# A fused transformer block with two-part float32r scores, 1024-key maxima, and side work per 512 tokens

## What was changed

It is a rewrite. The scores take two parts of q and k instead of three: the upper part is q with the low 12 bits cleared, the lower the rest, and the four products of width 8 stand on 32 rows, plus rows for the maximum. They are held as float32 and multiplied as float32r. Even and odd heads of a group lie in rows 0 to 63 and 64 to 127 of the operands, and scores alternate with maxima of the other half. A maximum is reduced over all 1024 keys at once from a two-bank tile, of which there are two; the negation comes with it. Everything that ScalarE empties goes through one ring of three banks (scores and side products). Side work is per 512 tokens instead of per 128. V no longer passes through DRAM, and the gates are folded into the output and down weights. The last chunk's feed-forward is cut in halves across VectorE and GpSimd.

```diff
-PARTS = 3
-ROWS = PARTS * PARTS * HD
-SHIFT = 96
-SROWS = SHIFT + 2
-MLEAD = 11
-PLEAD = 12
+HALF = 64
+ROWS = 4 * HD
+MROWS = ROWS + 1
+SHIFT = ROWS + 1
+SROWS = SHIFT + 2
+LEAD = 12
+UPPER = 0xFFFFF000
+ORDER = (0, 2, 1, 3)
...
-        kop = sb("kop", [P, NG, NR, S], BF16)
-        qop = sb("qop", [P, NG, NR, CH], BF16)
-        vop = sb("vop", [P, NG, KT, NR * VW])
+        kop = sb("kop", [P, NH // 2, S])
+        qop = sb("qop", [P, NH // 2, CH])
+        vst = sb("vst", [P, 2, KT, NH, VW])
...
-        st_ps = [psum(f"st{n}") for n in range(2)]
-        mx_ps = [psum(f"mx{n}") for n in range(3)]
-        o_ps = psum("o_ps")
-        a_ps = psum("a_ps")
-        b_ps = psum("b_ps")
+        ring_ps = [psum(f"ring{n}") for n in range(3)]
+        mx_ps = [psum(f"mx{n}", 2 * 512) for n in range(2)]
+        o_ps = psum("o_ps")
...
+        def misc(i, kt, at):
+            c, g = i // NG, i % NG
+            here = (g, kt, at)
+            if kt == 5 and at == 0 and i + 1 < STEPS:
+                return ("nmT", i + 1)
+            if c + 2 < NCH:
+                for key, when in (("pT", (0, 6, 0)), ("k", (0, 7, 0)), ("q", (0, 7, 1)), ("v", (1, 0, 0))):
+                    if here == when:
+                        return (key, c + 2)
+            ...
+                for m, when in enumerate(((3, 6, 1), (3, 7, 0), (3, 7, 1))):
+                    if here == when:
+                        return ("hT", c - 1, m)
...
 # TensorE
+            def free(key):
+                need(pe, s_emp, RN[key] - 2)
+                return bank(key)
+            def mxfree(key):
+                need(pe, s_mxe, MN[key] - 1)
+                return mxbank(key)
-                nc.tensor.matmul(mx_ps[u % 3][:, :], qop[0:SHIFT, slot, head, q * P:(q + 1) * P],
-                                 kop[0:SHIFT, slot, head, half * 512:(half + 1) * 512], start=True, stop=True).then_inc(s_mx, 1)
+                rows = slice(HALF * a, HALF * a + MROWS)
+                last = nc.tensor.matmul(mxbank(("mx", u))[:, half * 512:(half + 1) * 512],
+                                        qop[rows, 2 * g + v, q * P:(q + 1) * P].bitcast(F32R),
+                                        kop[rows, 2 * g + v, half * 512:(half + 1) * 512].bitcast(F32R), start=True, stop=True)
-                nc.tensor.matmul(st_ps[n % 2][:, :], kop[0:SROWS, g, r, kt * P:(kt + 1) * P],
-                                 qop[0:SROWS, g, r, :], start=True, stop=True).then_inc(s_st, 1)
+                at = HALF * (r % 2)
+                nc.tensor.matmul(free(("st", i, kt, idx))[:, :], kop[at:at + SROWS, 2 * g + r // 2, kt * P:(kt + 1) * P].bitcast(F32R),
+                                 qop[at:at + SROWS, 2 * g + r // 2, :].bitcast(F32R), start=True, stop=True).then_inc(s_full, 1)
...
+            for i in range(STEPS):
+                for kt in range(KT):
+                    ahead = 8 * i + kt + LEAD
+                    for idx in range(NR):
+                        scores(i, kt, idx)
+                        if ahead < TK:
+                            mx(2 * ahead + idx // 2, idx % 2)
+                        if idx == 1:
+                            if kt == 2 and i > 0:
+                                n_turn(i - 1)
+                            if misc(i, kt, 0):
+                                others(misc(i, kt, 0))
+                    if kt > 0:
+                        weighted(i, kt - 1)
+                    elif i > 0:
+                        weighted(i - 1, KT - 1)
+                    if misc(i, kt, 1):
+                        others(misc(i, kt, 1))
...
 # VectorE
-                v.tensor_reduce(mpart[:, par, u // 2, u % 2:u % 2 + 1], mx_ps[u % 3][:, :], AX_X, ALU.max).then_inc(s_mxr, 1)
-                v.tensor_tensor(mrow[:, par, :], mpart[:, par, :, 0], mpart[:, par, :, 1], ALU.max).then_inc(s_mrow, 1)
+                v.tensor_reduce(nm[:, j % 2, col:col + 1], mxbank(("mx", u))[:, :], AX_X, ALU.max, negate=True).then_inc(s_mxe, 1)
...
 # ScalarE
+                        nc.scalar.activation(prob[:, kt % 2, ORDER[idx], :], ps[:, :], ACT.Exp, scale=SCALE).then_inc(s_emp, 1)
+                        if idx % 2 == 1 and misc(i, kt, idx // 2):
+                            others(misc(i, kt, idx // 2))
...
 # GpSimd, per chunk of 512 tokens
+            for c in range(NCH):
+                f = c - 1
+                ...
+                if c >= 1:
+                    x_quant(f)
+                    for t in range(QT):
+                        gated(f, t, QT * f + t + 1)
+                    for h in range(2):
+                        h_scaled(h, 2 * f + h + 1, f + 1)
+                    for h in range(2):
+                        h_rounded(f, h, 2 * f + h + 1, 2 * f + h + 1, RN[("hT", f - 1, FT - 1)] + 1 if f > 0 else 0)
```

More of the change, by code:

```diff
@@ L6 @@
 F32 = mybir.dt.float32
-BF16 = mybir.dt.bfloat16
+F32R = mybir.dt.float32r
 U32 = mybir.dt.uint32
@@ L197, in adaln_block @@
[L197 to L206, removed]
@@ L229, in adaln_block @@
[L229 to L236, removed]
-            return {"gate": st_ps[0], "up": st_ps[1], "hq": mx_ps[0], "down": mx_ps[1], "xq": mx_ps[2]}[name]
-        block = ctx.enter_context(nc.Block())
@@ L241, in segments @@
-        def segments(chunk):
-            for c in range(NCH - 3):
-                chunk(c, min(c, 2))
-            yield "between"
-            for c in range(NCH - 3, NCH + 1):
-                chunk(c, c if c >= NCH - 1 else NCH - 3)
-        def has_attention(kind):
-            return kind <= 7
-        def has_p(kind):
-            return kind <= 2
-        def lagging(kind, g, lag):
-            return 4 * kind + g - lag >= 0 and (kind < 8 or 4 * kind + g - lag < NT)
-        def maxima(kind, g, kt):
-            ahead, hg = 1 + (kt + MLEAD - KT) // KT, (kt + MLEAD) % KT
-            return (ahead, hg) if kind < 7 or (kind == 7 and g + ahead < NG) else (None, hg)
@@ new lines, in adaln_block @@
+        RN, MN = {}, {}
+        for key in (("w",), ("pT", 0), ("pT", 1), ("k", 0), ("q", 0), ("k", 1), ("v", 0), ("v", 1), ("q", 1),
+                    ("row", 0), ("row", 1), ("row", 2), ("row", 3)):
+            RN[key] = len(RN)
+        for u in range(2 * LEAD):
+            MN[("mx", u)] = len(MN)
+            if u == 18:
+                RN[("nmT", 0)] = len(RN)
+        for i in range(STEPS):
+            for kt in range(KT):
+                for idx in range(NR):
+                    RN[("st", i, kt, idx)] = len(RN)
+                    if idx % 2 == 1 and 8 * i + kt + LEAD < TK:
+                        MN[("mx", 2 * (8 * i + kt + LEAD) + idx // 2)] = len(MN)
+                    if idx == 1 or idx == 3:
+                        if idx == 1 and kt == 2 and i > 0:
+                            MN[("N", i - 1)] = len(MN)
+                        if misc(i, kt, idx // 2):
+                            RN[misc(i, kt, idx // 2)] = len(RN)
@@ new lines, in adaln_block, with unit @@
+        MN[("N", STEPS - 1)] = len(MN)
+        for key in ([("down", LAST - 1), ("T1", LAST), ("O", LAST), ("T2", LAST, 0), ("T2", LAST, 1)]
+                    + [(k, LAST, t) for t in range(QT) for k in ("gate", "up")]
+                    + [("hT", LAST, h, n) for h in range(2) for n in range(2)]):
+            RN[key] = len(RN)
+        for h in range(2):
+            MN[("down", LAST, h)] = len(MN)
+        def unit(u):
+            j, kap, s = u // 16, u // 2 % 8, u % 2
+            return j, 1 - s, kap // 4, kap % 4
@@ L315, in _, with bank, mxbank @@
+        def bank(key):
+            return ring_ps[RN[key] % 3]
+        def mxbank(key):
+            return mx_ps[MN[key] % 2]
+        block = ctx.enter_context(nc.Block())
         @block.sync
@@ new lines, in _ @@
+            write_parts(0, 0, qparts_d, (s_lod, 2), s_qw)
+            write_parts(1, 1, kparts_d, (s_lod, 3), s_kw)
+            sp.wait_ge(s_fill, 4)
+            sp.wait_ge(s_qw, 32)
+            load_q(0, 0)
+            sp.wait_ge(s_kw, 64)
+            load_k(0, 0)
+            for g in range(1, NG):
+                load_k(g, 0)
+                load_q(g, 0)
+            write_parts(1, 0, qparts_d, (s_lo, 1), s_qw)
+            sp.dma_start(bo_bc[:, :], bo_d.rearrange("(o d) -> o d", o=1).to_broadcast([P, P])).then_inc(s_bo, 16)
@@ new lines, in m_turn @@
+            def m_turn(j):
+                ps = free(("nmT", j))
+                pe.wait_ge(s_nml, j + 1)
+                turn(ps[0:2 * NR * QT, 0:P], nmhl[:, :, :].rearrange("p s n -> p (s n)")).then_inc(s_full, 1)
+            p_turn(0)
+            p_turn(1)
+            p_proj("k", 0, 1)
+            p_proj("q", 0, 0)
+            p_proj("k", 1, 1)
+            p_v(0)
+            p_v(1)
+            p_proj("q", 1, 0)
+            pe.wait_ge(s_cbc, 1)
+            for b in range(B):
+                times(free(("row", b))[:, :], cbc[:, b, :], wmod[:, 2 * P:6 * P]).then_inc(s_full, 1)
@@ new lines, in _, with scores @@
+            pe.wait_ge(s_col, 2)
+            pe.wait_ge(s_fill, 4)
```

(219 more changed lines are left out.)

1565 lines of the change are left out of this document (726 added, 839 removed).

## What the kernel has to compute

```python
# x [4, 1024, 128] float32; 16 heads of width 8; FFN width 352
mod = (silu(c) @ wmod).reshape(4, 6, 1, 128)      # sa, ca, ga, sb, cb, gb per batch
ga, gb = sign(ga) * max(|ga|, 0.25), sign(gb) * max(|gb|, 0.25)
h = layernorm(x) * (1 + ca) + sa
q, k, v = heads(h @ Wq.T), heads(h @ Wk.T + bk), heads(h @ Wv.T)
scores = einsum('bhqd,bhkd->bhqk', q, k) / sqrt(8)
out = einsum('bhqk,bhkd->bhqd', softmax(scores), v)
x = x + ga * (merge(out) @ Wo.T + bo)
h = layernorm(x) * (1 + cb) + sb
# fp4 quantize + dequantize in blocks of 16 ahead of each product
g, u = fp4(h) @ fp4(w_gate).T, fp4(h) @ fp4(w_up).T
x = x + gb * (fp4(silu(g) * u) @ fp4(w_down).T)
```

## Where the time went without the edit

| | before |
|---|---|
| median of 3 runs | 986.43 us (986.39 to 988.01) |
| profiled execution, its own time | 988.63 us |
| span of the profiled execution | 986.8 us |
| PE busy | 913.6 us (93%), 5050 matmuls |
| VectorE busy | 846.9 us (86%), 1938 instructions |
| ScalarE busy | 702.6 us (71%), 1566 instructions |
| GpSimd busy | 366.3 us (37%), 629 instructions |
| granted TensorE clock, mean | 0.960 |

### One profiled run, no edit

One profiled execution on the slowest core, in us unless ns is written; L12 is line 12 of the kernel. 1 busy time (PEld: TensorE's weight loads), 2 busy tenths in 40 slices (PEclk: granted clock), 3 DMA queues, 4 the chain that ended last, 5 costly groups with the idle time before them and its releaser, 6 DMA issues.

```text
span 986.8 us, 15971 instructions
## 1 busy us (share of the span) xinstructions
PE 913.6 (93%) x5050; PEld 330.2 (33%) x5050; DVE 846.9 (86%) x1938; ACT 702.6 (71%) x1566; POOL 366.3 (37%) x629
## 2 busy tenths in 40 slices
PE   5299999999999999999999999999999999999744
PEld 3212222333333333433333333333333333332322
DVE  7799999888998888998999987899989998993385
ACT  3306777777888888888788887677777777778622
POOL 5500000124444444444444443433434433344432
PEclk9858999999999999999999999999999999999976
DMA  2832232323232231323232321212222222200000
GB/s 83 211 101 46 46 84 46 86 49 86 49 89 51 50 76 37 71 50 89 51 89 49 89 52 48 57 37 45 48 48 49 49 49 46 48 7 7 11 14 8
DMA packets 97851, 56.82 MB, mean 58 GB/s; under 512 B 39844, under 2 KB 88424, under 8 KB 97768
## 3 DMA queue, kind: packets, MB, share of 16 engines
q1 hardware_dynamic: 97768, 55.81, 24.2%
HBM read 38.49 MB, written 17.04 MB: 56 GB/s over the span
## 4 chain that ended last, share of the span: by engine, by line
PE 83%; DVE 9%; POOL 2%; ACT 2%; SPq 2%; DMA 1%; issue 1%; POOLq 0%; DVEq 0%; ACTq 0%
PE st L523 26%; PE o_ps L536 25%; PE mx L479 21%; DVE mpart L1008 3%; PE a_ps L436 2%; PE b_ps L592 2%; PE b_ps L626 2%; PE b_ps L650 2%; PE b_ps L436 1%; ACT prob L751 1%; SPq L345 1%; DMA vop<-vones 1%; PE a_ps L610 1%; PE a_ps L469 0%; PE a_ps L468 0%
## 5 line engine op out<-in xcount | busy, mean ns | idle before, releaser
L1008 DVE TENSOR_REDUCE mpart<-mx 128x1 f32<-128x512 f32 x1024 | 666.8, 678 | 81.4 <-PE mx L479 78.4
L751 ACT ACTIVATE prob<-st 128x512 f32<-128x512 f32 x1024 | 555.7, 596 | 164.7 <-PE st L523 162.6
L479 PE MATMUL mx<-kop,qop 96*128 96x512 bf16 x1024 | 399.6, 391 | 18.0 <-DMA vop<-vones 14.2
L523 PE MATMUL st<-qop,kop 98*128 98x512 bf16 x1024 | 393.0, 386 | 7.5 <-ACT prob L751 3.0
L536 PE MATMUL o_ps<-prob,vop 128*9 128x512 f32 x2048 | 268.4, 596 | 0.2 <-ACT osb L678 0.2
L523 PEld LDWEIGHTS st<-qop,kop 98*128 98x128 bf16 x1024 | 98.6, 97 | 357.5 <-ACT prob L751 278.6
L479 PEld LDWEIGHTS mx<-kop,qop 96*128 96x128 bf16 x1024 | 101.1, 99 | 91.6 <-DVE mpart L1008 30.9
L536 PEld LDWEIGHTS o_ps<-prob,vop 128*9 128x9 f32 x2048 | 30.7, 88 | 106.0 <-issue 96.9
L900 POOL TENSOR_TENSOR yg<-y,gate_tab 128x128 f32<-128x128 f32 x32 | 14.8, 464 | 123.8 <-ACT y L678 123.8
L919 POOL TENSOR_TENSOR ars<-ave,negpow 128x1 f32<-128x1 f32 x32 | 18.2, 569 | 102.4 <-DVE ave L1190 102.4
L850 POOL TENSOR_TENSOR prs<-pve,negpow 128x1 f32<-128x1 f32 x32 | 18.0, 564 | 77.7 <-DVE pve L996 77.7
(11 more groups left out here) (169 smaller groups left out, 962.6 us busy)
## 6 DMA issues: line engine op xcount, KB each, us to landing
kop<-kparts SPq DMA_DIRECT2D x96, 192.0 KB
qop<-qparts SPq DMA_DIRECT2D x32, 288.0 KB
qparts<-parts SPq DMA_DIRECT2D x36, 192.0 KB, 3.0
vop<-vones SPq DMA_DIRECT2D x32, 144.0 KB
qparts<-parts SPq DMA_DIRECT2D x6, 384.0 KB, 4.6
kparts<-parts SPq DMA_DIRECT2D x12, 192.0 KB, 2.7
xres<-in_L_attn_x SPq DMA_DIRECT2D x32, 64.0 KB, 1.9
out<-res SPq DMA_DIRECT2D x32, 64.0 KB, 1.6
```

The lines of the kernel that those rows point to most:

```text
L479: nc.tensor.matmul(mx_ps[u % 3][:, :], qop[0:SHIFT, slot, head, q * P:(q + 1) * P], kop[0:SHIFT, slot, head, half * 512:(half + 1) * 512], ...
L523: nc.tensor.matmul(st_ps[n % 2][:, :], kop[0:SROWS, g, r, kt * P:(kt + 1) * P], qop[0:SROWS, g, r, :], start=True, stop=True).then_inc(s_s ...
L751: nc.scalar.activation(prob[:, kt % 2, r, :], st_ps[r % 2][:, :], ACT.Exp, scale=SCALE)\
L1008: v.tensor_reduce(mpart[:, par, u // 2, u % 2:u % 2 + 1], mx_ps[u % 3][:, :], AX_X, ALU.max).then_inc(s_mxr, 1)
```

## Measured

Change in run time: +12.3%.

The changed kernel takes 1110.89 us (median of 4 runs, 1102.66 to 1124.01) against 986.41 us (985.49 to 988.01): a ratio of 1.123, 95% interval 1.117 to 1.130. The ratio compares the means of the fast runs, and the run of 1124.01 us, more than 1.5% above the fastest, counts as a slow one. The kernel is slower by 12%, where 860 us were forecast. The profiled execution took 1110.83 us, with a span of 1109.1 us and a mean granted clock of 0.800 (0.960 before).

A forecast was written before the change was run, and what follows sets the result against it. The prediction built on VectorE's 2.65 us per key tile plus about 8% coupling, 2.87 us, so the loop 735 us; with 72 us ahead and 52 us at the end it summed to 859, predicting 860 us, range 810 to 925.

The forecast's parts named there:

- TensorE's clock: Attention loop: the prediction names no clock; it assumes a float32r matmul streams like a bfloat16 one.
- PE's side products: Attention loop, PE: named for the kernel before, but given no time in the new 2.2 to 2.9 us per key tile.
- A key tile at full clock: Attention loop: one key tile takes 2.65 x 1.08 = 2.87 us, so the loop 735 us.
- VectorE's 2.65 us per key tile: Attention loop: VectorE's maximum reads at 2.36 us plus about 0.3 us of side work per key tile.
- 8% for coupling: Attention loop: about 8% lost to coupling between engines, put on VectorE's 2.65 us per key tile.
- 2.2 to 2.9 us for scores, maxima and the float32 group: Attention loop, PE per key tile: eight matmuls in 1.0 to 1.8 us, plus the float32 group.
- the three engines that the forecast called almost equally loaded: Attention loop before: PE about 2.9 us plus side products, VectorE 2.94, ScalarE 2.61 per key tile; none alone sets 3.31.
- VectorE's reads: Attention loop: four maximum reads of 0.65 us become two of about 1.18, so 2.36 instead of 2.60 us per key tile.
- its side work: Attention loop, VectorE: side work in fewer, larger instructions keeps about 0.3 us per key tile.
- The overlap of the row halves: Attention loop, PE: row halves overlap at least partly, so eight score and maximum matmuls take 1.0 to 1.8 us.
- The ends: Outside the loop: the stretch ahead goes from 78 to about 72 us, the end from 61 to about 52.
- The way to the other side: Attention loop: half-rate float32r without overlap, key tile 4.7 us, kernel about 1,330 us; slower by over 0.2% had 0.09.

## Looking back

### Why the forecast of a faster kernel was wrong

The forecast was 860 us (range 810 to 925) with a chance of 0.90 for faster. The kernel took 1110.89 us (median) against 986.41 us before, a ratio of 1.123. Two steps of the forecast failed: it took TensorE's clock as given, and it left PE's side products out of the sum for a key tile.

**The main cause of the slower kernel is TensorE's clock.** The change cut the rows of the two big matmul kinds from 98 and 96 to 35 and 33. The forecast took PE's times at full clock and never asked whether the clock would stay. In the changed kernel the mean granted clock is 0.800 (0.960 before), and between 136 and 172 us PE was busy without a gap and stayed at 1.2 GHz. Three results show that the rows do it:

- in the kernel of before, cutting the rows to 35 and 33 took the clock from 0.960 to 0.514 and the time to 1756.65 us;
- in the changed kernel, score matmuls over all 64 rows of their half, with the same sums, gave a clock of 0.923 and 1015.85 us;
- with both kinds over one row half the clock was 0.702, over all 128 rows 0.958, with the same columns and format (1353.74 and 1067.05 us).

The first kernel and the one over 128 rows also had all softmax weights at one, which is not the cause, since one of them had the lowest clock and the other a high one.

The 64-row kernel's span is 1014.1 us, 95.0 less than the 1109.1 of the changed kernel. So, by one run each, the missing rows of the scores hold some 95 of the 122.3 us that the change lost. Float32r is not the cause: the same rows read as bfloat16 still had a clock of 0.845. Nor is it that the matmuls run side by side: one after the other they had 0.702.

The Trainium skill, TensorE: Matmul & The Clock Gate, Part 1, says that the default state is throttled and activity releases the throttle. The traces agree in so far as the clock depends on what PE does. Its section "Why this matters for your kernels" ties drops to idle gaps between bursts of matmuls. Here the measurement decides otherwise: with few rows PE had no gap for 600 us in one kernel and stayed at the half level. Whether the waits that VectorE's long side instructions cause play a part too stays open. With these instructions cut to 16 columns the kernel took 1050.00 us at a clock of 0.854 instead of 1110.89 at 0.800; but with an extra full-row matmul per key tile in both, the cut raised the time from 1092.80 to 1122.36 us.

**A key tile at full clock was put at 2.87 us and takes 3.2 to 4.0.** This is the second step that failed, and by the 64-row kernel it is the larger part of the miss of 251 us. That kernel had a clock of 0.95 in its loop and still took 1015.85 us, above the range: its loop is 892.5 us where 735 were forecast. Three steps of the changed kernel at full clock take 27.28, 25.65 and 28.48 us, and the fourth 32.28 us (from the 64-row kernel, where it once ran at full clock). That is 113.7 us for 32 key tiles, 3.55 us each, where before took 107.4 and the forecast had 92.

The forecast built its sum on VectorE's 2.65 us per key tile and added 8% for coupling. It gave PE 2.2 to 2.9 us for scores, maxima and the float32 group, and nothing for the side products. A key tile without side products, in the changed kernel at full clock:

```profile
495.38 0.49 PE L491 MATMUL ring<-qop,kop 35*128 35x512 f32 x1
...
496.99 1.05 PE L398 MATMUL o_ps<-prob,vst 128*9 128x512 f32 x8
497.96 0.50 PE L491 MATMUL ring<-qop,kop 35*128 35x512 f32 x1
```

It takes 2.58 us, as forecast: 1.61 us to the float32 group, a wait for a bank included, and 0.97 us for the group. The side products keep PE busy for about 22 us more in the four steps, 0.70 us per key tile. In the third head group they are:

```profile
L398 PE MATMUL ring<-wgT,xqT 128*128 128x352 f32 x8 | 3.4, 511 | 0.0
L398 PE MATMUL ring<-wuT,xqT 128*128 128x352 f32 x8 | 3.3, 498 | 0.5 <-ACT gc L654 0.5
L395 PE MATMUL mx<-ident,osb 128*128 128x128 f32 x4 | 0.7, 286 | 0.0
L395 PE MATMUL ring<-ident,nmhl 128*32 128x128 f32 x1 | 0.3, 284 | 0.2 <-ACT gc L654 0.2
```

In all PE is busy for 103.0 of the 113.7 us, 3.22 us per key tile, against 2.9 us for VectorE and 2.5 for ScalarE (forecast 2.55). Before it was busy for 554.74 of 560 us: of the three engines that the forecast called almost equally loaded, PE alone was already full at 3.31 us per key tile. With 8% on 3.22 us the forecast would have had 3.5 us, close to what was measured. The rest is that each step has another bound, since the side work now comes in lumps per 512 tokens:

- in the second head group VectorE is busy 23.56 of 25.65 us;
- in the third PE is busy 26.73 of 28.48 us, with the float32 gate and up products;
- in the fourth neither is full. VectorE's long instructions keep a two-bank maximum tile unread, PE waits for it (3.6 us in the 32.28, in four waits of at most 1.6), and ScalarE behind PE. With these instructions cut to 16 columns PE waited 0.9 us for such a tile and the step took 28.6 us.

**VectorE's reads were right, its side work was not.** A read of 1024 keys was put at 1.18 us and takes 613.6/512 = 1.20. Side work was put at 0.3 us per key tile; the four steps of the changed kernel have VectorE busy 23.56, 20.35, 27.17 and 21.34 us, 23.1 on average, less 16 reads of 1.20 that leaves 0.49. Part of it is contention with GpSimd, whose instructions have grown too; how much in all was not measured. The timeline of the changed kernel:

```profile
555.88 1.68 POOL L932 TENSOR_TENSOR th<-uc,tg 128x704 f32<-128x704 f32 x1
...
556.35 1.25 DVE L1082 TENSOR_SCALAR nmhl<-nm 128x16 uint32<-128x16 uint32 x1
...
557.64 1.42 POOL L936 TENSOR_TENSOR hq<-th,hsc 128x704 f32<-128x704 f32 x1
...
L1082 DVE TENSOR_SCALAR nmhl<-nm x32: 174/498/1250, 57.4 to 1003.0; 128x16 uint32<-128x16 uint32 x32
```

The last line gives shortest, median and longest: a 16-column instruction takes 174 ns at its shortest, and up to 1250 ns when it starts inside a GpSimd instruction of 1.68 us, at whose end (557.56) it ends (557.60). A 704-column instruction of VectorE varies in the same way, from 526 to 1596 ns. The Trainium skill, SBUF — State Buffer, section "SBUF: two separate sides", says that VectorE, in some of its modes and forms, and GpSimd share a port pair as an exclusive lock, held for a whole instruction. This trace agrees, though it does not show the mode.

**The overlap of the row halves was right.** A pair starts within 0.01 us, pairs follow at 0.34 us, and the four pairs of the key tile above take 1.61 us, inside the 1.0 to 1.8 us assumed. **The ends were right too.** The loop starts at 67 us (72 forecast) and the stretch behind it takes 53 us (52 forecast). Against before the two stretches together are 19 us shorter, while the loop is 141 us longer.

**The way to the other side was named wrongly.** It was to be float32r at half the bfloat16 rate without overlap, 1,330 us. Neither happened. The rival that did come, the clock, was missing from the forecast.

### What to carry to other kernels

Before you shrink a contraction or pack it into row halves to save PE time, ask whether the clock will stay: compare the granted clock, not only busy time, and try padding the operands with rows of zeros and ones, which here gave back 95 us for no change in the sums. Add every engine's side work to its sum, also that of the engine whose main work you have just made cheaper: here 0.70 us per key tile of it made PE, at 3.22 us, the fullest engine. Then cost the loop step by step: where long side instructions of VectorE kept a two-deep buffer unread, PE waited 3.6 us in a step of 32.3, and ScalarE behind it. And on VectorE and GpSimd a longer instruction on one side can be a longer hold on the other.

### What the runs showed of the hardware

The granted clock depended on how many rows the matmuls address, at equal columns: in the kernel of before 0.514 with 35 and 33 rows (PE busy 97% of the span), 0.960 with 98 and 96 (93%). Rows that multiply ones by zeros counted: 0.923 in place of 0.800 with the scores over 64 rows in place of 35. In windows of 2 us of the changed kernel the clock read 0.50 or 1.00, but for those in which it changed (0.69 and 0.92). The same step of one kernel came out either way, 28.6 us at full clock or 36.1 us at 0.72. That is likely also why the changed kernel's runs spread over 21 us and those of before over 2.5; this last link was not tested.
